# Seven block products in place of eight for the attention outputs of the first half of the batches

## What was changed

The first half of the batches computes its outputs with the seven products too, and both halves use one slot function on each engine (in the diff `slot`, which replaces `slot_first` and `slot_second`). For this the sums of the values, the two extra carries through `at_stage` and the fifth VectorE add come into the slots of the first half. The sums of head weights (`t1` to `t4`) are used by the half that makes them; block b12, which no product uses, is no longer split into a high and a low part; `t4` lives with the other weights and is stored with them; the sums of a pair of heads are made at the start of the slot behind the one that made the heads (`sum_heads`). The halves of a head's fold get separate tiles for the high part, and one half of the rope product stands earlier in the slot.

```diff
-    TURNED_AT, VALUE_OF = (0, 1, 3, 2), ((A11, A12), (A21, A22))
+    TURNED_AT = (0, 1, 3, 2)
...
-    LOWS = ("t4", "t2", "t1", "t3")
-    STORES = 2
-    GROUP_STEPS, OUTS, ADDS, STAGED = 8 * QUADS, 4, 5, 2
+    LOWS = ("t2", "t1", "t3", "t4")
+    ADDS, STAGED = 5, 2
...
-        made_t4 = [home(4 * (PACK * c + UNUSED), f"at_made_t4{c}", [P, CH], F32R) for c in (1, 0)]
...
-                       for o, ops in RUNS[p] for z, op in enumerate(ops) if op in MADE[:3]} for p in range(2)]
-        for p in range(2):
-            made_whole[p]["t4"] = home(4 * UNUSED, f"at_made_whole{p}_t4", [P, CH])[:]
+                       for o, ops in RUNS[p] for z, op in enumerate(ops) if op in MADE} for p in range(2)]
...
-        stage = [home(o, f"at_stage{i}", [P, CH]) for i, o in enumerate((4 * (PACK + UNUSED), 198656))]
+        stage_at = (4 * (PACK + UNUSED), 4 * UNUSED, 198656)
+        stage_0, stage_1, stage_2 = (home(o, f"at_stage{i}", [P, CH]) for i, o in enumerate(stage_at))
+        stage = [[stage_0, stage_1], [stage_0, stage_2]]
...
-        proj_hi = home(198656, "ab_proj_hi", [P, CH], F32R)
+        proj_hi = [home(o, f"ab_proj_hi{n}", [P, CH], F32R) for n, o in enumerate((198656, stage_at[0]))]
...
+        def cut_made(q, p, op):
+            return first_made(q, p) + LOWS.index(op) + 1
+
+        def latents(m, s):
+            return PAIR * (UNITS * m + s // 2 + 2) + s % 2 + 1
+
+        def making_first(kind, s):
+
+            return {0: (0, 1), 6: (1, 0)}.get(s) if kind == "full" or (kind, s) == ("switch", 0) else None
 
...
-            def store_t4(q, p):
-
-                sp.wait_ge(t4_lo, 2 * q + p + 1)
-                for half in range(2):
-                    sp.dma_start(wvo_of(q, p, 2)[:, half * CH:(half + 1) * CH], as_f32(made_t4[half][:])).then_inc(t4_out, 16)
-
             def store_wvo(q, p):
 
-                sp.wait_ge(made_lo, (len(MADE) - 1) * (2 * q + p + 1))
-                for j in (1, 0):
+                sp.wait_ge(made_lo, first_made(q, p) + len(MADE))
+                for j in range(3):
                     sp.dma_start(wvo_of(q, p, j), as_f32(wvo_runs[p][j][:]).rearrange("p o a n -> p (o a n)")).then_inc(
                         wvo_out[p], 16)
...
-            def absorb_half(m, s, n, i, use, taken):
+            def absorb_half(m, s, n, i, use, taken=None):
 
                 pe.wait_ge(w_lo_done, cuts(m, s, n))
-                pe.wait_ge(q_taken, taken)
+                if n:
+                    pe.wait_ge(ql_out, latents(m, s))
+                else:
+                    pe.wait_ge(q_taken, taken)
                 low = ring_low[i]
-                three_passes(pe, qbank[use % 2][:], uv_hi[:], low[:, 0:DV], proj_hi[:],
+                three_passes(pe, qbank[use % 2][:], uv_hi[:], low[:, 0:DV], proj_hi[n][:],
                              low[:, DV + n * CH:DV + (n + 1) * CH], True, True).then_inc(ab_mm, 1)
...
-            def output(m, s, bl):
-                pair, _ = place(s)
-                for n in range(2):
-                    pe.wait_ge(added, 4 * (STEPS * m + s) + 2 * bl + n + 1)
-                    for h in range(PAIR):
-                        at, weight = VALUE_OF[bl][h], wvo[pair][block_of(h, n)]
-                        ins = three_passes(pe, outb[n][:], val_hi[s % 2][:, at], val_lo[s % 2][:, at],
-                                           weight[:, 0], weight[:, 1], h == 0, h == PAIR - 1)
-                    ins.then_inc(out_ready, 1)
...
+            def weights_made(m, s, kind, op):
+
+                if kind in ("full", "switch") and s in (0, 2):
+                    pe.wait_ge(made_lo, cut_made(m, place(s)[0], op))
+
+            def product_1(m, s, kind, first):
 
                 pair, _ = place(s)
-                if s in (0, 2):
+                if kind in ("full", "switch"):
+                    pe.wait_ge(q_taken, first + (USE[kind][0] + 3 if pair else -3))
+                elif s in (0, 2):
                     pe.wait_ge(wvo_in[pair], 16 * len(RUNS[pair]) * (m - QUADS + 1))
...
-            def slot_first(m, s, end, kind, first):
-
-                use = USE[kind]
+                for half in halves:
+                    rope_half(ROPE_AT[s], half, use[s] + 1 + half, first + use[s] + half)
+
+            def slot(m, s, end, kind, first):
+
+                use, part = USE[kind], absorbed(kind, s)
+                sooner = s in ROPE_AT and kind in ("full", "switch") and not opens(m, s, 1)
                 next_scores(m, s, end, kind, first)
-                pair, _ = place(s)
-
-                pe.wait_ge(q_taken, first + (use[0] + 3 if pair else -3))
-                output(m, s, 0)
-                next_latent(m, s, end, kind, first)
-                values(m, s + 1, group_of(kind, s + 1))
-                part = absorbed(kind, s)
-                if part and part[0] == "B":
-                    absorb_half(m, s, 0, (AHEAD + part[3]) % 2, use[s] + 1, first + use[s])
-                output(m, s, 1)
-                if s in ROPE_AT:
-                    next_rope(m, s, kind, first)
+                product_1(m, s, kind, first)
+                product_2(m, s)
+                if s + 1 < end:
+                    values(m, s + 1, group_of(kind, s + 1))
+                else:
+                    cross_turn(1)
+                product_6(m, s, kind)
+                next_latent(m, s, end, kind, first, range(QT - 1))
+                if is_late(m, s):
+                    product_7(m, s, kind)
+                    product_5(m, s, kind)
+                    product_4(m, s, kind)
+                    product_3(m, s)
+                else:
+                    product_5(m, s, kind)
+                    product_7(m, s, kind)
+                    next_latent(m, s, end, kind, first, range(QT - 1, QT))
+                    if part and part[0] == "B":
+                        absorb_half(m, s, 0, (AHEAD + part[3]) % 2, use[s] + 1, first + use[s])
+                    if sooner:
+                        next_rope(m, s, kind, first, (0,))
+                    product_3(m, s)
+                    product_4(m, s, kind)
+                if s in ROPE_AT and end > STEPS:
...
+                    to = made_whole[h // 2]["t3"] if (h % 2, n) == (0, 1) else wvo[h // 2][block_of(h % 2, n)][:, 0]
+                    act.activation(to, qbank[(use + n) % 2][:], ACT.Copy).then_inc(ab_hi, 1)
...
+            def keep(m, s, group, name):
 
                 z = ("P1", "P2").index(name)
                 act.wait_ge(pool_added, pool_adds_later(m, s) - STAGED + z + 1)
                 act.wait_ge(out_ready, outs_later(m, s) + z + 1)
-                act.activation(stage[z][:], outb[FACTORS[name][2]][:], ACT.Copy).then_inc(staged, 1)
+                act.activation(stage[group][z][:], outb[FACTORS[name][2]][:], ACT.Copy).then_inc(staged, 1)
...
+            def slot(m, s, end, kind, first):
...
+                add(m, s, group, 0)
+                if heads and s < 7:
+                    cut_half(m, s, 1, (AHEAD + part[3]) % 2)
+                if heads and s == 0:
+                    normalise(m, s + 2)
...
+                if of:
+                    make_low(m + of[0], of[1], LOWS[:2] if s == 1 and not opens(m, s, 1) else LOWS[:1])
...
+                if s + 1 < end:
+                    value_sums(m, s + 1)
...
+                if of:
+                    make_low(m + of[0], of[1], LOWS[2:] if s == 1 and not opens(m, s, 1) else LOWS[1:])
...
-                    weight = wvo[h // 2][block_of(h % 2, n)]
                     dve.wait_ge(ab_hi, part + n + 1)
-                    dve.tensor_tensor(weight[:, 1], of, as_f32(weight[:, 0]), ALU.subtract)
+                    if (h % 2, n) != (0, 1):
+                        weight = wvo[h // 2][block_of(h % 2, n)]
+                        dve.tensor_tensor(weight[:, 1], of, as_f32(weight[:, 0]), ALU.subtract)
                 if h % 2 == 0:
                     dve.tensor_tensor(whole["t1"], whole["t3"], left, ALU.subtract).then_inc(made, 1)
                     dve.wait_ge(made, count + 1)
-                else:
-                    dve.tensor_tensor(whole["t2"], right, whole["t1"], ALU.subtract).then_inc(made, 1)
-                    dve.tensor_tensor(whole["t3"], right, whole["t3"], ALU.subtract).then_inc(made, 1)
-                    dve.wait_ge(made, count + 2)
-                    if not (isinstance(q, int) and (q, h) == (0, 1)):
-                        dve.wait_ge(t4_out, 16 * 2 * (2 * q + h // 2))
-                    dve.tensor_tensor(whole["t4"], left, whole["t2"], ALU.subtract).then_inc(made, 1)
-                    dve.wait_ge(made, count + 4)
+                    dve.sem_inc(q_taken, 2)
+
+            def sum_heads(q, p, use):
+
+                whole, count = made_whole[p], first_made(q, p)
+                left, right = qbank[use % 2][:], qbank[(use + 1) % 2][:]
+                dve.tensor_tensor(whole["t2"], right, whole["t1"], ALU.subtract).then_inc(made, 1)
```

(168 more changed lines are left out.)

265 lines of the change are left out of this document (100 added, 165 removed).

## What the kernel has to compute

```python
c_q, c_kv = h @ w_q_down, h @ w_kv_down              # h = layernorm(x); ranks 384 and 128
q_lat = einsum('bhsd,hdr->bhsr', q_nope, wuk)
scores = einsum('bhsr,btr->bhst', q_lat, c_kv) + einsum('bhsd,btd->bhst', q_rope, k_rope)
probs = softmax(causal(scores / sqrt(192)))
out_lat = einsum('bhst,btr->bhsr', probs, c_kv)      # "values" in the kernel
out = einsum('bhsr,hdr->bhsd', out_lat, wuv)         # folded: wuv and w_out make one
x = x + out @ w_out                                  # 128 x 1024 block for each head
```

## The kernel as it stood

| | |
|---|---|
| median of 3 runs | 1969.47 us (1968.48 to 1969.69) |
| span of the profiled execution | 1967.5 us |
| TensorE (PE) busy | 1955.3 us, 99% |
| VectorE (DVE) busy | 1456.9 us, 74% |
| ScalarE (ACT) busy | 1033.6 us, 53% |
| GpSimd (POOL) busy | 807.4 us, 41% |
| DMA | 393.12 MB, mean 200 GB/s |
| chain of waits that ended last | PE 87%, DVE 4%, DMA 1% |

### One profiled run, no edit

How to read it: one execution, slowest core, us unless ns; L and a number is a source line. 1 busy time by engine, 2 the same in 40 slices (tenths; PEclk the granted TensorE clock), 3 DMA queues, 4 the chain that set the end, 5 groups by cost and what they waited for, 6 DMA issues and landing times.

```text
span 1967.5 us, 31709 instructions
## 1 busy us (share of the span) xinstructions
PE 1955.3 (99%) x10240; PEld 1653.5 (84%) x10240; DVE 1456.9 (74%) x2414; ACT 1033.6 (53%) x2408; POOL 807.4 (41%) x699
## 2 busy tenths in 40 slices
PE   9999999999999999999999999999999999999999
PEld 7887888888888888888888888888888777888887
DVE  6867666666666666667777777777778889896676
ACT  5454545454445454534555555555556557776441
POOL 5445435353534343533656555565565511000000
DMA  9838363636363636469455462644628277456644
GB/s 357 318 104 294 137 236 132 240 126 242 123 249 118 252 115 256 159 249 341 167 206 167 154 228 75 224 155 156 229 84 300 73 256 263 190 214 234 247 150 172
DMA packets 88615, 393.12 MB, mean 200 GB/s; under 512 B 9696, under 2 KB 10208, under 8 KB 69472
## 3 DMA queue, kind: packets, MB, share of 16 engines
q1 hardware_dynamic: 88544, 392.21, 56.5%
HBM read 236.46 MB, written 155.71 MB: 199 GB/s over the span
## 4 chain that ended last, share of the span: by engine, by line
PE 87%; DVE 4%; DMA 1%; issue 0%; ACT 0%; POOL 0%; DVEq 0%; ACTq 0%
PE at_qbank L57 7%; PE at_qbank L56 7%; PE at_qbank L55 7%; PE at_out L55 6%; PE at_out L57 6%; PE at_out L56 6%; PE at_score L1211 6%; PE at_out L1258 5%; PE at_out L1262 5%; PE at_out L1259 5%; PE at_score L1202 3%; PE at_turned L1223 3%; PE at_qbank L1563 2%; PE at_score L1563 2%; PE at_out L1563 2%; PE at_value L56 2%
## 5 line engine op out<-in xcount | busy, mean ns | idle before, releaser
L1733 ACT ACTIVATE at_probs<-at_probs,at_row_stats 128x128 f32<-128x128 f32 x512 | 198.6, 389 | 168.3 <-DVE at_row_stats L2506 168.3
L2549 DVE TENSOR_TENSOR at_acc<-at_out,at_acc 128x512 f32<-128x512 f32 x320 | 219.5, 690 | 58.7 <-PE at_out L1262 58.3
L2165 POOL TENSOR_TENSOR at_probs<-at_probs,at_row_stats 128x512 f32<-128x512 f32 x128 | 133.6, 1044 | 279.6 <-DVE at_row_stats L2511 279.6
L1739 ACT ACTIVATE at_pT_hi<-at_turned 128x512 fp32r<-128x512 f32 x128 | 76.5, 598 | 285.6 <-PE at_turned L1223 285.6
L55 PE MATMUL at_out<-at_wvo,at_val_hi 128*128 128x512 f32 x512 | 207.5, 405 | 1.9 <-DVE at_acc L2557 1.9
L2204 POOL TENSOR_TENSOR at_acc<-at_stage,at_acc 128x512 f32<-128x512 f32 x128 | 166.0, 1297 | 95.2 <-ACT at_stage L1709 89.6
L57 PE MATMUL at_out<-at_wvo,at_val_lo 128*128 128x512 f32 x512 | 200.2, 391 | 0.0
L56 PE MATMUL at_out<-at_wvo,at_val_hi 128*128 128x512 f32 x512 | 199.9, 390 | 0.0
L2557 DVE TENSOR_TENSOR at_acc<-at_out,at_acc 128x512 f32<-128x512 f32 x256 | 175.4, 685 | 30.2 <-PE at_out L57 28.1
L1258 PE MATMUL at_out<-at_wvo,at_val_hi 128*128 128x512 f32 x448 | 183.0, 409 | 2.2 <-POOL at_val_lo L2192 0.8
L1259 PE MATMUL at_out<-at_wvo,at_val_hi 128*128 128x512 f32 x448 | 175.1, 391 | 0.0
(11 more groups left out here) (301 smaller groups left out, 5258.1 us busy)
## 6 DMA issues: line engine op xcount, KB each, us to landing
parts_d<-at_rope_tmp SPq DMA_DIRECT2D x32, 1024.0 KB, 6.1
at_qrope<-parts_d SPq DMA_DIRECT2D x128, 256.0 KB, 5.3
wvo_d<-at_wvo SPq DMA_DIRECT2D x16, 2048.0 KB, 11.1
at_wvo<-wvo_d SPq DMA_DIRECT2D x16, 2048.0 KB, 8.2
ff_w_d<-ff_w SPq DMA_DIRECT2D x21, 1024.0 KB, 5.0
ff_w<-ff_w_d SPq DMA_DIRECT2D x21, 1024.0 KB, 4.8
ab_raw<-in_w_heads SPq DMA_DIRECT2D x32, 576.0 KB, 8.5
wvo_d<-at_wvo SPq DMA_DIRECT2D x16, 1024.0 KB, 6.7
```

The lines of the kernel that those rows point to most:

```text
L1733: ins = act.activation(probs[i][:, j, :], probs[i][:, j, :], ACT.Exp, bias=nmax[i][:, j:j + 1], accum_out=sums[i][:, j:j + 1])
L2165: pool.tensor_tensor(probs[i][:], probs[i][:], rsum[i].unsqueeze(2).to_broadcast([P, PARTS, SEQ]), ALU.mult).then_inc(probs_ready, 1)
L2549: dve.tensor_tensor(at, outb[FACTORS[name][2]][:], at, ALU.add).then_inc(added, 1)
```

## Forecast, written ahead of the run

TensorE's passes were taken as the limit: 1969.5 - 44 = 1925.5 us as lower bound, plus 3 to 5 us of TensorE waits, gave a forecast of 1929 us, 8 times in 10 between 1922 and 1945 us.

## Measured

New time over old: 0.983, so faster.

The changed kernel took 1935.36 us (1934.66 to 1937.20, 4 runs) against 1969.36 us; the ratio is 0.983 with a 95% interval of 0.981 to 0.985, so 34 us less. The profiled execution of the changed kernel was the longest of its four (the spans of the other three were 1932.9 to 1933.6 us).

What follows compares the result with a forecast made beforehand.

Steps and rivals of the forecast that it cites:

- A pass costs 0.23 us, not the 0.39 us of its row, and the slots lose 44 us: First half, TensorE: three passes fewer in each of 64 slots, at 0.23 us between starts, save 44 us.
- The other engines have room, by slot of 11.4 us: VectorE 9.6, GpSimd 9.2 and ScalarE 8.1 us of work: First-half slots: VectorE 9.6 and GpSimd 9.2 of 11.4 us, ScalarE 5.8 plus 2.3 us; none becomes the limit on average.
- TensorE waits in one or two slots of each quad, 3 to 5 us in all: First-half slots with weight sums and rope parts: uneven extra GpSimd work makes TensorE wait, 3 to 5 us in all.
- The order of stores does not matter, as DMA is at half load: Transfers: the change in order of stores should not matter, because DMA is at half load; no cost counted.
- GpSimd late in nearly every slot, and a slower kernel: First half: GpSimd, over 80% busy, delays TensorE 0.8 us a slot, 51 us against 44, ending at 1977 us; slower: 0.05.

## Looking back

### Why the prediction came close and where it missed

The main cause of the gain is the one the prediction gave: one block product of three TensorE passes fewer in each of 64 slots. With these three passes issued again and all else left as changed, the kernel took 1975.5 us in place of 1935.4, and before the change it took 1969.4 us.

- *A pass costs 0.23 us, not the 0.39 us of its row, and the slots lose 44 us.* Right. The starts of passes are 0.228 us apart, and the unhindered slots went from 11.40 to 10.72 us, 43.7 us over 64 slots. Whoever multiplies the row's duration gets 75 us. The Trainium skill, page "TensorE: Matmul & The Clock Gate", section "Wait — 56ns, not 53.3ns?", gives 215.7 ns from start to start for 512 columns at 2.4 GHz and 426.7 at 1.2 GHz. The trace agrees at the lower clock (0.42 to 0.43 us) and is 6% above it at the full one (0.228 us), and the measured figure is the one to use here.
- *The other engines have room, by slot of 11.4 us: VectorE 9.6, GpSimd 9.2 and ScalarE 8.1 us of work.* Right on the average. In the window of 200 us they were busy for 164.6, 158.7 and 139.5 us, which at 11.57 us a slot are 9.5, 9.2 and 8.1 us.
- *TensorE waits in one or two slots of each quad, 3 to 5 us in all.* The step that missed, by its size. The engine was right, and the place in part: slots 7 and 0 of a quad (of slots 0 to 7) are 0.44 and 0.42 us too long. They are those in which the fold of a head (the product that makes its folded weights) meets the splits of the weight sums; slot 1, which has sums and a rope part but no fold, lost 0.05 us. That is close to 1 us a quad, 6.8 us over seven. The start added 0.4 us and the switch from the first half to the second 4.4 us in the profiled execution, 11.6 us in all; by the medians of the runs it was 9.7 us (43.7 less 34.0). Taking 1.7 us of GpSimd's adds out of each of these two slots freed slot 0 altogether (11.20 to 10.79 us) and slot 7 not at all. In slot 0 the chain goes from GpSimd's first add to ScalarE's high part of the head's projection, which the change puts in the place that this add frees, and from there to GpSimd's split; whether the load or the shared place weighs more is open. With GpSimd's split of the projection moved ahead and three quarters of its softmax division left out in slot 7, that slot fell from 11.2 to 10.94 us. And with the three passes issued again, ahead of the slot's first product P1, slot 7 kept its wait (11.91 us where slot 6 had 11.47): it is a chain from the adds of P1 and P2 (the two products that ScalarE carries and GpSimd adds) and ScalarE's high part to GpSimd's splits, which moved with P1 and kept its distance to the fold. The prediction had counted such waits as a matter of load alone.
- *The order of stores does not matter, as DMA is at half load.* Right on the stores, but its reason left out one place. Half load was the mean of a middle window; at the switch the transfers were busy for 95% of 18 us, at 365 GB/s, and at 422 GB/s while TensorE waited for the second half's first head weights. The Trainium skill, page "DMA: Bandwidth & Descriptors", section "Where 436 GB/s comes from", puts the ceiling of the fabric at 435 GB/s. The trace's 422 GB/s lies 3% below it. The shorter slots cut the time from issue to need of the weights from 21.6 to 16.9 us, their last part took 18.2 us to land in place of 15.9, and TensorE waited 2.6 us and then ran for some 3 us at the lower clock: the first slot of the second half took 13.5 us in place of 9.4. Two runs show that this is the cause. With the three passes issued again, and so the longer slots back, that slot took 9.37 us, so the new order of stores by itself loses nothing there. With the load of the weights issued ahead of that of x it took 9.37 us too, with the slots left short.
- *GpSimd late in nearly every slot, and a slower kernel.* Did not occur: slots 2 to 6 have no loss.

The measured time, 6 us above the predicted one, is thus the gain as forecast, less waits that were two to three times as large as forecast (9.7 us by the medians, for 3 to 5).

### What to carry to other kernels

Price a TensorE pass by the distance between starts, and look for small waits in these distances too; the list of idle times showed 1.1 us of waiting for GpSimd's splits where the slots had lost 6.8. When an engine's work is cut in a repeating slot, check each slot for itself and not the mean, and ask of every chain through the other engines where in the slot it starts and how far that is from the instruction that waits for it. When a tile gets a new place, look at who must have finished with that place first. A shorter stage also shortens the time for every transfer issued within it: look at the DMA share where the data change over, and issue first what is needed first.

### What was not expected of the hardware

- A quad of the second half took 83.04 us in some executions and 83.17 in others, evenly in every slot (9.36 or 9.38 us), with the same code: the changed kernel showed both. Over the second half that is 1.0 us. Two kernels with the same second half, run on one chip, differed so as well. What decides it is not shown. Differences of 1 us between runs here mean nothing for that reason.
- The clock fell only after the longest of the waits at the switch. After 2.6 us without a pass it was at the lower level from 885.2 to about 888.6 us and cost some 1.5 us (4.2 us lost, 2.6 of them waiting). After an idle time of 1.5 us at this place in the same kernel run once more, and of 1.8 us with GpSimd's split moved ahead, the mean granted clock of 880 to 900 us was 1.00, and in the first execution, with 2.4 us of idle time by the profile, 0.91.
